# Expert biases as an fp32 addition on VectorE instead of a zero-padded product on TensorE

**Profile.** How to read it: one execution, slowest core, us unless ns; L and a number is a source line. 1 busy time by engine, 2 the same in 40 slices (tenths; PEclk the granted TensorE clock), 3 DMA queues, 4 the chain that set the end, 5 groups by cost and what they waited for, 6 DMA issues and landing times.

```text
span 1202.4 us, 28841 instructions
## 1 busy us (share of the span) xinstructions
PE 1043.9 (87%) x8640; PEld 917.6 (76%) x8641; DVE 757.5 (63%) x2131; ACT 530.4 (44%) x1368; POOL 417.4 (35%) x370
## 2 busy tenths in 40 slices
PE   4689899998989899898998989988528999999994
PEld 3578788887878777787887878877417999999993
DVE  6466767667676776766767666675783444444441
ACT  2243635445354443635436354453714444444442
POOL 1213243242432424234142432424141444433343
PEclk8699998999999999999989999999858999999997
DMA  5110101101011010110101011004422444444442
GB/s 181 63 32 7 35 29 47 39 18 39 26 48 39 18 39 26 39 41 26 39 18 39 26 48 39 18 32 189 146 64 52 72 68 69 70 66 70 70 70 27
DMA packets 45998, 62.71 MB, mean 52 GB/s; under 512 B 7792, under 2 KB 38528, under 8 KB 45840
## 3 DMA queue, kind: packets, MB, share of 16 engines
q1 hardware_dynamic: 31376, 43.78, 11.6%
q0 software_dynamic: 14016, 18.01, 9.3%
q10 hardware_dynamic: 576, 0.53, 0.1%
HBM read 38.78 MB, written 23.48 MB: 52 GB/s over the span
## 4 chain that ended last, share of the span: by engine, by line
PE 47%; DVE 25%; issue 11%; POOL 6%; ACT 6%; DMA 3%; DVEq 1%; POOLq 0%; SPq 0%; ACTq 0%
PE psum L538 39%; DVE R L1023 3%; ACT pr L1517 3%; DVE nmx L1084 3%; POOL rstd L1707 3%; PE psum L901 2%; PE psum L555 2%; DVE stats L966 2%; POOL rot_a L1712 2%; DVE xn L975 2%; DVE pT L1096 2%; DMA out<-yo,yi 2%; PE psum L882 1%; POOL veps L1705 1%; PE psum L720 1%
## 5 line engine op out<-in xcount | busy, mean ns | idle before, releaser
L1799 POOL DMA_INDIRECT out<-yo,yi x72 | 111.6, 1549 | 187.0 <-DMA out<-yo,yi 152.7
L1517 ACT ACTIVATE pr<-psum,nmx 128x256 f32<-128x256 f32 x256 | 118.7, 487 | 64.8 <-DVE nmx L1084 64.8
L1728 POOL TENSOR_TENSOR ctx_l<-ctx_raw,ctx_h 128x1024 fp32r<-128x1024 f32 x16 | 38.0, 2377 | 256.1 <-ACT ctx_h L1503 256.1
L538 PE MATMUL psum<-w,xT 128*128 x432 | 120.3, 415 | 0.4 <-DVE xT L1393 0.4
L538 PE MATMUL psum<-w,hT 128*128 x864 | 120.0, 288 | 0.2 <-issue 0.2
L538 PEld LDWEIGHTS psum<-w,hT 128*128 128x128 f32 x864 | 106.9, 189 | 0.7 <-issue 0.7
L1084 DVE TENSOR_REDUCE nmx<-psum 128x2 f32<-128x512 f32 x128 | 79.4, 684 | 38.6 <-PE psum L538 38.6
L1398 DVE TENSOR_TENSOR hT<-psum,hT 128x512 fp32r<-128x512 f32 x72 | 49.8, 691 | 77.1 <-ACT hT L1663 77.1
L538 PEld LDWEIGHTS psum<-w,xT 128*128 128x128 f32 x432 | 77.2, 192 | 14.3 <-issue 0.8
L720 PE MATMUL psum<-ident,pr 128*128 128x128 f32 x512 | 84.8, 335 | 3.1 <-ACT pr L1517 3.1
L1663 ACT ACTIVATE hT<-psum 128x512 fp32r<-128x512 f32 x72 | 43.1, 599 | 93.9 <-PE psum L901 93.9
(11 more groups left out here) (211 smaller groups left out, 2632.4 us busy)
## 6 DMA issues: line engine op xcount, KB each, us to landing
xt<-slot_in SPq DMA_DIRECT2D x72, 130.0 KB, 2.1
ctx_raw<-in_ctxT SPq DMA_DIRECT2D x16, 512.0 KB, 3.4
w<-in_ew SPq DMA_DIRECT2D x16, 512.0 KB, 7.1
xa<-in_x SPq DMA_DIRECT2D x16, 256.0 KB, 3.7
out<-xc SPq DMA_DIRECT2D x16, 256.0 KB, 2.2
mrow<-in_maskrow SPq DMA_DIRECT2D x16, 128.0 KB, 3.6
out<-yo,yi POOLq DMA_INDIRECT x72, 3.8
pr<-in_wsT SPq DMA_DIRECT2D x1, 1024.0 KB, 9.8
```

Of the source, the lines that this page charges most:

```text
L538: return nc.tensor.matmul(o, l, r, start=first, stop=last)
L1517: ins = A.activation(pr[:, h, :], xbank(n)[:, g * T:(g + 1) * T], ACT.Exp, bias=nmx[:, t, h:h + 1], accum_out=rsum[:, t, h:h + 1])
L1728: G.tensor_tensor(ctx_l[:].rearrange("p c s -> p (c s)"), ctx_raw[:].rearrange("p c s -> p (c s)"), ctx_h[:].rearrange("p c s -> p (c s)") ...
L1799: G.indirect_dma_start(out[:, :], bass.IndirectOffsetOnAxis(ap=yi[:, k:k + 1], axis=0), yo[:, k, :], None, compute_op=ALU.add).then_inc(ad ...
```

**Old kernel.**

- median of 3 runs: 1206.46 us (1205.23 to 1206.49)
- profiled execution: 1204.2 us, span 1202.4 us
- TensorE matmul busy: 1043.9 us (87%)
- VectorE busy: 757.5 us (63%)
- ScalarE busy: 530.4 us (44%)
- GpSimd busy: 417.4 us (35%)
- accumulating stores of GpSimd (L1799): 72, median 3.8 us from issue to landing

**Computes.**

```python
# x: (16, 256, 256); retention layer and cross attention come first, then the expert layer:
def _L0_ffn_ref(x, rw1, rb1, rw2, rb2, ew1, eb1, ew2, eb2):
    B, F, D, H, E, K = (4, 512, 256, 512, 8, 2)
    t = x.reshape(b * f, d)                              # 4096 rows
    logits = jax.nn.silu(t @ rw1 + rb1) @ rw2 + rb2
    vals, idx = jax.lax.top_k(logits, K)
    masked = jnp.full_like(logits, -jnp.inf).at[rows, idx].set(vals)
    w = jax.nn.softmax(masked, axis=1)
    eh = jax.nn.silu(jnp.einsum('td,edh->teh', t, ew1) + eb1[None])
    eo = jnp.einsum('teh,ehd->ted', eh, ew2) + eb2[None]
    y = t + jnp.einsum('te,ted->td', w, eo)
    return y.reshape(b, f, d)
x = x + _L0_attn_ref(_layernorm(x), ...)
x = x + _L0_xattn_ref(ctx_2048, _layernorm(x), ...)
x = x + _L0_ffn_ref(_layernorm(x), ...)
```

**Patch.** Both bias products of a tile are gone, and with them `ones2`, the split of the biases, the memset of `bias` on GpSimd and its four DMAs. `bias` is now fp32, loaded to all 128 partitions by two DMAs of SP. VectorE adds it to the product in PSUM and writes `hsum` or `ysum` in SBUF; ScalarE reads these. VectorE now also reads the expert's number from `tab` into a register. TensorE's slots are released by VectorE's addition, where ScalarE's reading released them.

```diff
+            sp.wait_ge(x_filled, x_item(B - 1, X_O))
+            sp.dma_start(bias[:, 0:E * H], eb1.partition_broadcast(P)).then_inc(bias_in, 16)
+            sp.dma_start(bias[:, E * H:], eb2.partition_broadcast(P)).then_inc(bias_in, 16)
             store_x2(B - 1)
...
             def hidden(i, e, slot):
                 pe.wait_ge(xT_lo, done(i))
-                pe.wait_ge(sil_s, done(i - 2))
+                pe.wait_ge(hsum_s, done(i - 2))
                 o = psum[:, 2 + slot, :]
                 for k in range(KD):
                     for n, (a, w) in enumerate(PAIRS):
-                        mm(o, xT[:, slot, a, k * P:(k + 1) * P],
+                        last = mm(o, xT[:, slot, a, k * P:(k + 1) * P],
                            w12[:, bass.ds(e, 1), 0, w, k * H:(k + 1) * H].rearrange("p a f -> p (a f)"),
-                           k == 0 and n == 0, False)
-                mm(o, ones2[:], bias[:, bass.ds(e * H, H)], False, True).then_inc(l1_f, 1)
+                           k == 0 and n == 0, k == KD - 1 and n == 2)
+                last.then_inc(l1_f, 1)
...
(output: the same, with ysum_s for y_s)
...
+            def expert(i):
+                return dve.value_load(tab[0:1, 0, bass.ds(i, 1)], min_val=0, max_val=E - 1)
+
+            def add_hidden(i, e, slot):
+                dve.wait_ge(l1_f, done(i))
+                dve.wait_ge(sil_s, done(i - 2))
+                V.tensor_tensor(hsum[:, slot, :], psum[:, 2 + slot, :], bias[:, bass.ds(e * H, H)], ALU.add
+                                ).then_inc(hsum_s, 1)
+
+            def add_out(i, e, slot):
+                dve.wait_ge(l2_f, done(i))
+                dve.wait_ge(y_s, done(i - 2))
+                V.tensor_tensor(ysum[:, slot, :], psum[:, 6 + slot, 0:D], bias[:, bass.ds(e * D + E * H, D)], ALU.add
+                                ).then_inc(ysum_s, 1)
...
(VectorE)
             def step(i, half, k, rows=True, out=True, turned=True):
                 slot = k % 2
+                if k == 0:
+                    experts[k] = expert(i)
+                if out:
+                    add_out(i - 3, experts[k - 3] if k > 2 else expert(i - 3), 1 - slot)
                 if rows:
                     low_rows(i + 1, 1 - slot)
                     pick_weight(i + 1, half + slot, 1 - slot)
+                add_hidden(i, experts[k], slot)
+                if k < 3:
+                    experts[k + 1] = expert(i + 1)
                 if out:
                     number(i - 3, (k + 1) % 4)
                 if turned:
                     low_hidden(i - 1, 1 - slot)
...
+            dve.wait_ge(bias_in, 2 * 16)
...
(ScalarE)
             def silu(i, slot):
-                act.wait_ge(l1_f, done(i))
+                act.wait_ge(hsum_s, done(i))
                 act.wait_ge(hT_f, done(i - 2))
-                A.activation(hid[:, slot, :], psum[:, 2 + slot, :], ACT.Silu).then_inc(sil_s, 1)
+                A.activation(hid[:, slot, :], hsum[:, slot, :], ACT.Silu).then_inc(sil_s, 1)
...
             def weigh(i, place):
-                act.wait_ge(l2_f, done(i))
+                act.wait_ge(ysum_s, done(i))
...
-                A.activation(yo[:, place, :], psum[:, 6 + place % 2, 0:D], ACT.Copy, scale=w_tile[:, bass.ds(i, 1)]
+                A.activation(yo[:, place, :], ysum[:, place % 2, :], ACT.Copy, scale=w_tile[:, bass.ds(i, 1)]
```

More of the change, by code:

```diff
@@ L109, in build @@
         tab = sb("tab", [P, 3, FT], i32)
-        b_raw = sb("b_raw", [P, E * (H + D) // P])
-        b_parts = sb("b_parts", [P, 2, E * (H + D) // P], f32r)
-        ones2 = sb("ones2", [P, P], f32r)
         ident = sb("ident", [P, P])
@@ L179, in build @@
         dec = s1("dec", [P, NH])
-        ones1 = s1("ones1", [P, P])
         ones1b = s1("ones1b", [P, P], bf16)
@@ L243, in build @@
         w12 = s2("w12", [P, E, 2, 2, KD * H], f32r)
-        bias = s2("bias", [P, E * (H + D)], f32r)
+        bias = s2("bias", [P, E * (H + D)])
         xt = s2("xt", [P, 2, ROW])
@@ L247, in build @@
         hid = s2("hid", [P, 2, H])
+        hsum = s2("hsum", [P, 2, H])
+        ysum = s2("ysum", [P, 2, D])
         hT = s2("hT", [P, 2, 2, KH * P], f32r)
@@ L253, in build @@
         yi = s2("yi", [P, 4], u32)
-        ld = {n: sem("ld_" + n) for n in ("ident", "rot", "decay", "const", "wqk", "wv", "wg", "wp", "ws", "wt", "wo", "r", "r2", "ffn")}
+        ld = {n: sem("ld_" + n) for n in ("ident", "rot", "decay", "const", "wqk", "wv", "wg", "wp", "ws", "wt", "wo", "r", "r2")}
         r_filled = sem("r_filled")
@@ L268, in build @@
         setup = sem("setup")
-        ones_s = sem("ones_s")
         setup2 = sem("setup2")
@@ L336, in build @@
         yi_s = sem("yi_s")
-        b_parts_s = sem("b_parts_s")
         bias_in = sem("bias_in")
-        zeros_s = sem("zeros_s")
+        hsum_s = sem("hsum_s")
+        ysum_s = sem("ysum_s")
         added = [sem(f"added{n}") for n in range(2)]
@@ L471, in _ @@
             load("r", w_r1[:], rw1)
-            load("ffn", b_raw[:, 0:E * H // P], eb1)
-            load("ffn", b_raw[:, E * H // P:], eb2)
             with sp.Fori(1, B - 1) as b:
@@ L906, in output @@
                 pe.wait_ge(hT_lo, done(i))
-                pe.wait_ge(y_s, done(i - 2))
+                pe.wait_ge(ysum_s, done(i - 2))
                 o = psum[:, 6 + slot, 0:D]
@@ L910, in output @@
                     for n, (a, w) in enumerate(PAIRS):
-                        mm(o, hT[:, slot, a, k * P:(k + 1) * P],
+                        last = mm(o, hT[:, slot, a, k * P:(k + 1) * P],
                            w12[:, bass.ds(e, 1), 1, w, k * D:(k + 1) * D].rearrange("p a f -> p (a f)"),
-                           k == 0 and n == 0, False)
-                mm(o, ones2[:], bias[:, bass.ds(e * D + E * H, D)], False, True).then_inc(l2_f, 1)
+                           k == 0 and n == 0, k == KH - 1 and n == 2)
+                last.then_inc(l2_f, 1)
             experts = {}
@@ L939, in _ @@
             pe.wait_ge(tab_s, 1)
-            pe.wait_ge(bias_in, 4 * 16)
             turn_rows(0, 0, 0)
@@ L1258, in _ @@
             V.memset(mhalf[:], -0.5)
[L1259 to L1263, removed]
             V.memset(ones1b[:], 1.0)
@@ L1327, in _ @@
             r_y(0)
[L1328 to L1332, removed]
             turn(1, True, True, False)
@@ L1355, in after @@
                 dve.wait_ge(n_s, steps[0])
-            for count in (xT_lo, hT_lo):
+            for count in (xT_lo, hT_lo, hsum_s, ysum_s):
                 dve.sem_inc(count, 2)
@@ L1411, in pick_weight @@
                                 ).then_inc(picked, 1)
+            experts = {}
+            def expert(i):
[10 more added lines that the diff above has]
+                                ).then_inc(ysum_s, 1)
             def number(i, place):
@@ L1440, in _ @@
             step(FT - 1, FT // 2 - 1, 3, rows=False)
+            add_out(FT - 3, expert(FT - 3), 1)
             low_hidden(FT - 1, 1)
             for i in range(FT - 3, FT):
+                if i > FT - 3:
+                    add_out(i, expert(i), i % 2)
                 number(i, i % 4)
@@ L1773, in _ @@
             turn(B, False, True, True)
[L1774 to L1780, removed]
             turn(B + 1, False, False, True)
@@ L1887 @@
         "ew1": a["L0_ffn_ew1"].reshape(E, KD, P, H).transpose(2, 0, 1, 3).reshape(P, E, KD * H),
-        "eb1": a["L0_ffn_eb1"].reshape(P, E * H // P),
-        "ew2": a["L0_ffn_ew2"].reshape(E, KH, P, D).transpose(2, 0, 1, 3).reshape(P, E, KH * D), "eb2": a["L0_ffn_eb2"].reshape(P, E * D // P),
+        "eb1": a["L0_ffn_eb1"].reshape(E * H),
+        "ew2": a["L0_ffn_ew2"].reshape(E, KH, P, D).transpose(2, 0, 1, 3).reshape(P, E, KH * D), "eb2": a["L0_ffn_eb2"].reshape(E * D),
         **shape_constants(),
```

**Effect.** Faster: a run takes 1.4% less time than it did.

The changed kernel takes 1188.39 us (1185.79 to 1190.14, 4 runs) against 1206.47 us before: ratio 0.9855, interval [0.984, 0.987]. That is 18.1 us less, where 22 us less was forecast. The profiled execution has a span of 1186.6 us, 15.8 us less than before.

The account below looks back on a forecast made before the run. TensorE was taken to bound the expert stage: 68 x 0.35 = 23.8 us gained, less about 1 us for row numbers and perhaps 1 us for the bias load, leaves 22 us: 1184 us, range 1180 to 1195.

Parts of the forecast that it names:

- The main cause: Expert stage, TensorE: two products fewer per tile take 0.35 us off each lap, to about 3.49 us; 68 tiles gain 23.8 us.
- The additions' length: Expert stage, VectorE: two added passes from PSUM take 691 and 425 ns, 1.12 us more per tile; busy 2.96 of 3.49.
- The step that failed: Expert stage, between a product and ScalarE: the two additions' delay is hidden by two slots each, so it costs nothing.
- The rival: VectorE's 1.75 register reads per tile, 0.54 plus 0.2 us each, don't overlap: lap about 4.4 us, 1247 us; chance of slower 0.08.
- The wider load: Bias load before the expert stage, 128 times wider: perhaps 1 us given back, though it has idle DMA time.
- The tail: Last four tiles' accumulating stores keep their length and move forward; about 1 us goes back for row numbers following VectorE's added pass.

**Why the prediction was mostly right, and where it missed.**

The forecast was 1184 us, 22 us less; measured were 1188.39 us, 18.1 us less, inside the range of 1180 to 1195. "The stage" is below the time from TensorE's first turn of the SiLU's result `hid` to its last, and a lap is the time from one tile to the next.

**The main cause, right.** The expert stage is bound by TensorE, and the two bias products per tile were on its path; taking them away is what made the kernel faster. With both products gone and nothing put in their place the kernel took 1176.13 us, and the stage shrank from 268.3 to 243.0 us. An undisturbed lap is 3.46 us where 3.49 was forecast, against 3.83 before, so the products were worth 25.3 us where 23.8 was put down.

**The additions' length, right.** 691 and 425 ns were taken from subtractions of the same shapes; 692 and 425 were measured. VectorE was forecast at 2.96 us busy per lap and shows 39.46 / 50 x 3.60 = 2.84.

**The step that failed: "with two slots each TensorE comes back for the result a whole step later, so I take that to be hidden".** The forecast put the additions' place between a product and ScalarE at nothing. It is hidden as far as the engine goes: in the steady part of the stage TensorE itself never waits for `hid`. But `hid` used to be done 1.88 us before it was turned, and with the addition and VectorE's register reads ahead of it that is 0.43 us once in four tiles. TensorE's sequencer comes by earlier than the engine, and there it does wait. At 14 of 15 such places its next record starts 0.056 to 0.058 us after `hid` was done; at the one at 1010 us of the span it had stood still for 0.52 us. It has no room for that: besides the expert numbers, which take 0.69 us each, it does register work ahead of every product of the experts, and without the bias products all this fills 13.4 to 13.8 of the 13.85 us that four tiles take. Before, it waited for 1.05 of 15.32 us. So each fourth lap is about 3.99 us in place of 3.46, and this gives back 8.8 us of 25.3.

It takes a late `hid` and TensorE's register work together, as the runs show:

| what the run has | stage, us | kernel, us |
|---|---|---|
| no bias products, no additions | 243.0 | 1176.13 |
| the same, with VectorE's reads | 243.2 | 1177.64 |
| additions and VectorE's reads, TensorE with one expert for all tiles, so without its reads and its register work per product | 243.0 | 1177.56 |
| additions, a single read of VectorE | 246.1 | 1180.78 |
| additions and all reads (the changed kernel) | 251.8 | 1188.39 |

Three things stay open. Which part of TensorE's register work matters, the six reads of four tiles or the work per product, was not tried apart. In the run with a single read of VectorE the sequencer doesn't wait for `hid`, which is done 1.41 us ahead; there TensorE's own register loads take 374 ns in the mean where 305 were seen elsewhere, and what slows them is not known. That the wait for `hid` is what holds the sequencer is read from its records and was not tried by itself.

The Trainium skill, in "Advanced Engine Details and Errata", section "Sequencer and Instruction Queues", has the sequencer push engine instructions into a queue, where they wait for their semaphores, while it goes on with its own control instructions. The traces agree in that the sequencer works ahead of its engine. They differ at the weight load that waits for `hid`: where the sequencer is there first, it starts its next record only 0.06 us after `hid` is done. The measurement decides here.

**The rival, right in kind.** The strongest way to the other side was register reads in VectorE's queue that don't overlap. The pair at the loop's edge doesn't: VectorE stands still for 1.35 us there. But elsewhere the gap is 0.2 us, and the load itself takes 0.30 us, where 0.2 was supposed. VectorE was not the limit: it does all its reads and additions in laps of 3.46 us once TensorE has neither its reads nor its register work per product. The work that had no room was TensorE's old one.

**A term that was missing: the memset.** The forecast gave back 1 us for a wider bias load and left out that the change also removes GpSimd's memset of 128 x 6144 values, which stood on the path: two normalising passes of VectorE took 5.53 us beside it and 0.73 us without it. With the memset alone put back they took 5.53 us again, and the last batch 47.6 us in place of 42.7: 4.9 us. The wider load, for which 1 us was put down, cost nothing that shows. The Trainium skill, in "SBUF — State Buffer", section "Who interferes with whom", has VectorE's single-input passes in a two-port mode and GpSimd's instructions exclude one another for a whole instruction; the trace agrees, as the passes end 0.47 us after the memset does.

**The tail, right in size.** The stores at the end keep their pace (1160.69, 1165.35, 1169.82, 1174.25) and moved forward with the stage; 1.4 us were lost there, where 1 was forecast. The reason given, that the row numbers follow the added pass, is not borne out for all of it: with no additions at all, from the last turn of `hid` to the last store is 14.2 us, against 13.4 before and 14.8 in the changed kernel.

The sum in hindsight: 25.3 from the products, less 8.8 for the long laps, plus 4.9 from the memset, less 1.4 at the end, is 20.0 us; the medians differ by 18.1 and the profiled executions by 15.8. The two misses had opposite signs, and it is luck that the total came out so near. The rest of the profiled pair lies in the first stage: the expert stage began 0.8 us earlier where the memset alone gives 4.9. The first of ScalarE's 16 copies into `t3T`, one per batch, is at 116.05 us before and at 118.22 us in the changed kernel's profile, but at 115.31 to 117.97 us in the other runs that have the changed kernel's first stage. What moves it stays open.

**What to carry to other kernels.**

When work is taken off the engine that sets the pace and given to one with idle time, add up not only the second engine's load but by how much its result comes before the first one needs it. That lead also pays for the register reads, address arithmetic and branches of the first engine's sequencer, which cost nothing while it lasts. Work taken off an engine can leave its sequencer as the next limit: count the sequencer's records too. And read what else a change deletes: a memset on GpSimd can sit on the path through VectorE.

**What was unexpected of the hardware.**

- A register read from SBUF takes about 0.7 us of a sequencer: 0.30 us the load itself, 0.15 to 0.19 us of register work and the steps between. Two in a row behind a branch idled VectorE for 1.35 us.
- TensorE's sequencer was nearly full: 97 records and 13.4 to 13.8 us of work in a turn of four tiles, 13.85 us long, with 48 of the records the register work of products whose weights are chosen by a register, 0.12 us apart. With one fixed expert it has 25 records and waits for 11.8 us.
- Costs that don't add: TensorE's register work with an early `hid` (stage of 243.0 us), the same with VectorE's reads (243.2), or VectorE's reads and additions without TensorE's register work (243.0) are free; all together take 251.8 us.
- By its records, TensorE's sequencer gets no further than a weight load that waits for a semaphore: its next record starts 0.056 to 0.058 us after `hid` was done in 14 of 15 turns.
- A sequencer without lead shows nearly 3 us after its cause (1010.55 and 1013.35 us), as "issue" of 0.09 to 0.27 us and somewhat longer product groups (1.57 for 1.39 us), with no wait for a semaphore beside it.
- A SiLU of 128x512 takes 630 ns from SBUF, where it took 594 from PSUM; the scaled copy of 128x256 takes 510 where it took 469. Both had room.
